# Token selection, attention and experts: roots by Ln and Exp, and a rearranged head

## The edit

The inverse roots of layer norm and lengths in the attention, and that of the first chunk in front of the experts, become Ln and Exp on ScalarE and one Newton round on VectorE. Lengths are scaled by 2^40 ahead of Ln and back behind it. The first layer of the distance table becomes one ScalarE activation with a scale per row instead of matmuls, and the reversed table is read out of the same result backwards. Weights come turned and with their biases from the host, so their transposes and copies go. The products of images 0 and 1 with the score weights move from GpSimd to VectorE, the zeroing of kT from GpSimd to ScalarE. x is loaded first, and the order of the head's work changes on VectorE, ScalarE and TensorE.

```diff
-NORMED = 1 + RSQRT
-LENGTHS = 3 + RSQRT
+NORMED = 4
+LENGTHS = 6
+NEWTON = 3
+LENBIG = 2.0 ** 40
 # sync
+            for b in range(2):
+                sp.dma_start(X[:, b, :, 0:C], x_v[b, :, :, :]).then_inc(x_loaded[b], 16)
             sp.dma_start(flip16[:, :, :], shifts).then_inc(flip_loaded, 16)
-            sp.dma_start(wscore[:, :], score_proj.rearrange("f o -> o f").broadcast_to([TP, C])).then_inc(c_wscore, 16)
-            for b in range(B):
+            for b in range(2, B):
...
-            for half in range(2):
-                sp.dma_start(w_raw[:, half, :], qkv_w[half * META:(half + 1) * META, :]).then_inc(c_qkvw, 16)
+            sp.dma_start(w_qkv[:, :], w_qkv_t).then_inc(c_qkvw, 16)
...
 # gpsimd
-            for b in range(B):
+            for b in range(2, B):
...
-            nc.gpsimd.memset(kT[:, :, :, :, :].bitcast(f32), 0.0).then_inc(const_pool, 1)
 # scalar
+            act.dma_start(wscore[:, :], score_proj.rearrange("f o -> o f").broadcast_to([TP, C])).then_inc(c_wscore, 16)
+            act.dma_start(m1[:, :], mlp1).then_inc(c_m1, 16)
+            act.dma_start(rel[:, :], rel_log.rearrange("(o n) -> o n", o=1).broadcast_to([META, REL])).then_inc(c_rel, 16)
+            nc.scalar.preload_act_table_set(EXP_LN)
...
+            nc.scalar.activation(zeroed, ident[:, 0:1].broadcast_to(list(zeroed.shape)), ACT.Copy,
+                                 scale=0.0).then_inc(keys_zeroed, 1)
+            act.wait_ge(c_rel, 16)
+            act.wait_ge(m1_bias, 1)
+            nc.scalar.activation(hid[:, :], rel[:, :], ACT.Relu, bias=m1b[:, :], scale=m1[:, 1:2]).then_inc(const_act, 1)
-            for r in range(2):
-                act.wait_ge(const_pe, r + 1)
-                nc.scalar.activation(hid[:, r * REL:(r + 1) * REL], s2[0:META, 512 * r:512 * r + REL], ACT.Relu,
-                                     bias=m1b[:, :]).then_inc(const_act, 1)
...
+            def token_root(g):
+                t = slice(2 * GROUPS[g][0], 2 * GROUPS[g][0] + kept(g))
+                act.wait_ge(ln_steps, NORMED * g + 1)
+                nc.scalar.activation(ln_l[:, t], ln_v[:, t], ACT.Ln).then_inc(ln_root, 1)
+                act.wait_ge(ln_root, 2 * g + 1)
+                nc.scalar.activation(ln_y[:, t], ln_l[:, t], ACT.Exp, scale=-0.5).then_inc(ln_root, 1)
...
+            token_root(0)
             gathered_tokens(1)
-            act.wait_ge(const_pe, 8)
-            nc.scalar.activation(w_qkv[0:C, 0:2 * META], MB[0:C, 0:2 * META], ACT.Copy).then_inc(const_act, 1)
-            nc.scalar.activation(w_proj[0:C, :], MB[0:C, 192:192 + C], ACT.Copy).then_inc(const_act, 1)
-            nc.scalar.activation(b1c[:, :], MB[:, 256:256 + E], ACT.Copy).then_inc(const_act, 1)
             normed_tokens(0)
+            token_root(1)
             queries_keys_values(0)
...
+            length_root(0)
...
             gathered_tokens(2)
+            length_root(1)
...
-            for u in range(3):
-                exps(0, u)
+            exps(0, 0)
+            token_root(2)
+            exps(0, 1)
+            exps(0, 2)
...
             queries_keys_values(3)
+            length_root(2)
...
+                if u == 6:
+                    norm_root(0)
...
+            nc.scalar.preload_act_table(ACT.Gelu)
 # vector
-            sum_score(0)
-            sum_score(1)
+            dve.wait_ge(c_m1, 16)
+            nc.vector.scalar_tensor_tensor(m1b[:, :], m1[:, 0:1], 0.0, m1[:, 2:3], ALU.mult, ALU.add).then_inc(m1_bias, 1)
+            dve.wait_ge(c_wscore, 16)
+            for b in range(2):
+                dve.wait_ge(x_loaded[b], 16)
+                nc.vector.tensor_tensor(prod[:, b, :, :], X[:, b, :, 0:C],
+                                        wscore[:, :].rearrange("p (o f) -> p o f", o=1).broadcast_to([TP, TC, C]),
+                                        ALU.mult).then_inc(own_products, 1)
+                sum_score(b)
...
-            sum_score(2)
-            sum_score(3)
+            dve.wait_ge(const_act, 3)
+            nc.vector.tensor_copy(dist16[:, 0, 1:1 + REL], dist[:, :]).then_inc(const_dve, 1)
             for i in range(3):
                 gate_step(0, i)
             moments(0)
-            for n in range(NORMED):
+            ln_step(0, 0)
+            sum_score(2)
+            sum_score(3)
+            for n in range(1, NORMED):
                 ln_step(0, n)
-                if n % 3 == 1 and n < 3 * TC:
-                    rank_column(2, n // 3)
             normalise(0)
...
 # tensor
-            keep_awake(7, ident)
+            keep_awake(10, ident)
             pe.wait_ge(const_pool, 8)
             pe.wait_ge(const_dve, 1)
             scores_row(0)
-            pe.wait_ge(c_rel, 16)
-            pe.wait_ge(c_m1t, 16)
-            for r in range(2):
-                mm(s2[0:META, 512 * r:512 * r + REL], m1t[:, :], rel[:, r * REL:(r + 1) * REL], start=True,
-                   stop=True).then_inc(const_pe, 1)
-                if r == 0:
-                    scores_row(1)
+            pe.wait_ge(c_m2, 32)
+            pe.wait_ge(const_act, 2)
+            mm(MB[0:H, 0:REL], m2t[:, :], hid[:, :], start=True, stop=True).then_inc(const_pe, 1)
+            scores_row(1)
             gather(0)
+            keep_awake(12)
+            scores_row(2)
             gather(1)
-            for r in range(2):
-                nc.tensor.transpose(MB[0:C, r * META:(r + 1) * META], w_raw[:, r, :], ident[0:META, 0:META]).then_inc(const_pe, 1)
-            nc.tensor.transpose(MB[0:C, 192:192 + C], wp_raw[:, :], ident[0:C, 0:C]).then_inc(const_pe, 1)
-            nc.tensor.transpose(MB[:, 256:256 + E], b1raw[:, :], ident[0:E, 0:E]).then_inc(const_pe, 1)
-            keep_awake(30)
+            keep_awake(20)
             transpose_tokens(0)
-            keep_awake(10)
+            keep_awake(8)
             queries_keys_values(0)
             keep_awake(12)
             gather(2)
             scores_row(3)
-            keep_awake(26)
+            keep_awake(10)
             transpose_tokens(1)
-            keep_awake(10)
+            keep_awake(6)
             queries_keys_values(1)
```

More of the change, by code:

```diff
@@ L56, in root @@
 def root(c):
-    return RSQRT
+    return RSQRT if c else NEWTON
 def chunk_tiles(c):
@@ L71, in normed @@
 def normed(c):
-    return sum(4 * tiles(k) + 3 + RSQRT for k in range(c))
+    return sum(4 * tiles(k) + 3 + root(k) for k in range(c))
 def passed(eng, sem, value):
@@ L85, in held, with audio_tower @@
     eng.sem_inc(spare, 1)
-def audio_tower(nc, x, score_proj, qkv_w, qkv_b, proj_w, proj_b, logit_scale, mlp1_w, mlp1_b,
-                mlp2_w, mlp2_b, gamma, beta, Wr, br, W1, b1, W2, b2, rel_log, shifts, dist_rows, out):
+def audio_tower(nc, x, score_proj, w_qkv_t, w_proj_t, logit_scale, mlp1, mlp2_t, mlp2_b,
+                gamma, beta, Wr, br, W1_t, b1_t, W2_t, b2, rel_log, shifts, dist_rows, out):
     f32, f16, i32 = mybir.dt.float32, mybir.dt.float16, mybir.dt.int32
@@ L154, in audio_tower @@
         len_v = sb("len_v", [HALF, B, 4 * H])
-        len_i = sb("len_i", [HALF, B, 4 * H], i32)
+        len_l = sb("len_l", [HALF, B, 4 * H])
+        len_s = sb("len_s", [HALF, B, 4 * H])
         len_y = sb("len_y", [HALF, B, 4 * H])
@@ L195, in audio_tower @@
         n_t = sb("n_t", [HALF, MAXTILES])
+        n_l = sb("n_l", [HALF, MAXTILES])
         n_x = sb("n_x", [HALF, MAXTILES, C])
@@ L234, in audio_tower @@
         qkv_at = (s2[:, 0:512], s2[:, 512:1024], MA, MA)
+        part_of = MB[0:H, 0:REL]
+        reversed_dist = bass.AP(part_of.tensor, part_of.offset + REL - 1, [part_of.ap[0], [-1, REL]])
         layer1 = (MC, s1[:, 0:512], s2[:, 1536:2048], s2[:, 512:1024])
@@ L237, in audio_tower @@
         last_half = s2[:, 512:1024]
[L239 to L245, removed]
@@ L246, in audio_tower @@
-        S = {n: sem(n) for n in names}
[L247 to L253, removed]
+        names = """c_wscore c_qkvw c_projw c_projb c_ls c_rel c_m2 c_moe c_moe2 const_pool const_dve
+            const_act const_pe experts_ready flip_loaded dist_stored q_loaded k_loaded products
+            score ranks_row rank_done onehot_done gathered sel_out qT1_out gate_steps ln_steps
+            xn_done xnT_ready xnT_out qkv_ready qkv_out len_steps qn_done stack_hi stack_lo t1_ready
+            t1_out v_done s1_ready neg_max t2_ready t2_out s2_ready exp_done pv_done oT_out to_ready
+            on_done onT_ready onT_out pr_ready h_done norm_steps xsT_ready xsT_out lg_ready gates0
+            gates1 gates2 th_done h_ready gelu_done y_ready y_read y_sum y_out h_copied y_last
+            out_done half_ready half_weighed ln_root len_root n_root m1_bias c_m1 own_products
+            keys_zeroed spare""".split()
@@ new lines, in audio_tower @@
+        S = {n: sem(n) for n in names}
+        (c_wscore, c_qkvw, c_projw, c_projb, c_ls, c_rel, c_m2, c_moe, c_moe2, const_pool,
+         const_dve, const_act, const_pe, experts_ready, flip_loaded, dist_stored, q_loaded,
```

(153 more changed lines are left out.)

62 lines of the change are left out of this document (20 added, 42 removed).

## The program it belongs to

```python
def tower(x):                                        # x: 32 x 375 x 64
    scores = x @ score_proj
    top_idx = top_k(scores, 187)                     # in order of score
    h = take(x, top_idx) * sigmoid(take(scores, top_idx))
    t = layernorm(h)                                 # (x - m) / sqrt(v + 1e-5)
    q, k, v = split(t @ qkv_w.T + qkv_b)             # 8 heads of 8
    qn, kn = q / max(|q|, 1e-12), k / max(|k|, 1e-12)
    attn = qn @ kn.T * exp(min(logit_scale, log 100))
    rel = sign(i - j) * log1p(|i - j|)               # first coordinate is 0
    bias = (relu(rel @ mlp1_w.T + mlp1_b) @ mlp2_w.T + mlp2_b)
    h = h + softmax(attn + bias) @ v @ proj_w.T + proj_b
    t = layernorm(h) * gamma + beta
    logits = t @ Wr + br                             # top 2 of 8 experts, softmax weights
    return h + sum(w_e * (gelu(t @ W1[e] + b1[e]) @ W2[e] + b2[e]))
```

## Baseline

| | |
|---|---|
| median of 3 runs | 117.04 us (116.85 to 117.09) |
| profiled execution, its own time | 115.78 us |
| its span, slowest core (all cores) | 114.0 us (112.4 to 114.0) |
| busy TensorE, VectorE, ScalarE, GpSimd | 98.0, 90.9, 50.0, 30.5 us |
| granted TensorE clock, mean of each core | 0.913 to 0.999 of full |

### Profiler output for the unedited kernel

One profiled execution on the slowest core, in us unless ns is written; L12 is line 12 of the kernel. 1 busy time (PEld: TensorE's weight loads), 2 busy tenths in 40 slices (PEclk: granted clock), 3 DMA queues, 4 the chain that ended last, 5 costly groups with the idle time before them and its releaser, 6 DMA issues. The chain is left out here.

```text
span 114.0 us, 2521 instructions; the slowest of 8 cores (112.4 to 114.0 us)
## 1 busy us (share of the span) xinstructions
PE 98.0 (86%) x871; PEld 71.4 (63%) x871; DVE 90.9 (80%) x371; ACT 50.0 (44%) x133; POOL 30.5 (27%) x63
## 2 busy tenths in 40 slices
PE   2919999999686979788899899998999999999950
PEld 2814554899584656554378346864785688888840
DVE  4727958995979999667973875798979989999992
ACT  4101132312167316843179216542778956537230
POOL 7983090000040000400013950000000006668720
PEclk9999999999999999999999999999999999999995
DMA  1341700003893000000000000000000000000000
GB/s 25 46 94 29 178 9 0 3 12 60 156 152 51 0 0 3 3 0 0 6 0 0 0 6 0 0 0 0 6 0 3 0 6 0 8 8 17 15 10 17
DMA packets 8220, 2.63 MB, mean 23 GB/s; under 512 B 5531, under 2 KB 8196, under 8 KB 8208
## 3 DMA queue, kind: packets, MB, share of 16 engines
q1 hardware_dynamic: 7098, 2.47, 11.6%
q10 hardware_dynamic: 1110, 0.01, 0.6%
HBM read 2.27 MB, written 0.21 MB: 22 GB/s over the span
## 5 line engine op out<-in xcount | busy, mean ns | idle before, releaser
L742 DVE TENSOR_REDUCE stack<-s 94x2 f16<-94x374 f32 x32 | 17.0, 546 | 3.5 <-PE s L1115 3.2
L451 ACT ACTIVATE P<-s 94x376 f32<-94x376 f32 (+1 forms) x32 | 15.1, 476 | 6.9 <-PE s L1143 6.8
L377 POOL TENSOR_TENSOR yw<-yw 94x256 f32<-94x256 f32 (+2 forms) x18 | 9.1, 504 | 30.8 <-DVE yw L853 29.9
L1140 PE MATMUL s<-bias_k,flip 96*94 96x376 f16 (+1 forms) x64 | 15.9, 329 | 1.5 <-ACT qT L444 0.7
L1241 PE MATMUL s<-ident 128*128 128x128 f16 (+1 forms) x142 | 14.3, 261 | 2.3 <-POOL ident L320 2.3
L1241 PEld LDWEIGHTS s<-ident 128*128 128x128 f16 (+1 forms) x142 | 12.8, 132 | 3.2 <-POOL ident L320 2.3
L351 POOL TENSOR_TENSOR stack<-qn,stack 94x128 f16<-94x128 f32 x8 | 3.2, 424 | 41.9 <-ACT stack L426 41.9
L1113 PE MATMUL s<-bias_q,flip 96*94 96x374 f16 x32 | 11.0, 342 | 3.0 <-DVE stack L742 1.8
L498 ACT ACTIVATE hT<-s,b1c 128x188 f32<-128x188 f32 x32 | 11.2, 418 | 3.1 <-PE s L1207 2.9
L1143 PE MATMUL s<-qT,kT 128*94 128x188 f16 (+1 forms) x64 | 10.4, 243 | 0.0
L1115 PE MATMUL s<-kT,qT 128*94 128x374 f16 x32 | 10.3, 323 | 0.0
(11 more groups left out here) (174 smaller groups left out, 190.6 us busy)
## 6 DMA issues: line engine op xcount, KB each, us to landing
w1raw<-in_L_ffn_W_dram SPq DMA_DIRECT2D x2, 256.0 KB
bias_k<-dist_rows_dram SPq DMA_DIRECT2D x2, 212.2 KB, 8.1
bias_q<-dist_rows_dram SPq DMA_DIRECT2D x1, 421.5 KB, 7.3
X<-in_x_dram SPq DMA_DIRECT2D x4, 93.8 KB
w<-in_L_ffn_W_dram SPq DMA_DIRECT2D x1, 256.0 KB
out_dram<-yo SPq DMA_DIRECT2D x4, 23.5 KB
out_dram<-yo SPq DMA_DIRECT2D x4, 23.2 KB
flip<-shifts_dram SPq DMA_DIRECT2D x1, 52.9 KB, 1.9
```

The source lines that it names most:

```text
L377: nc.gpsimd.tensor_tensor(yw[:, m, 0:half, :], yw[:, m, 0:half, :], yw[:, m, half:2 * half, :], ALU.add).then_inc(y_sum, 1)
L451: nc.scalar.activation(P[0:rows, pair, 2 * k:2 * k + 2, :].rearrange("p j l -> p (j l)"), s2[0:rows, 512 * k:512 * k + 2 * LQ], ACT.Exp, s ...
L742: nc.vector.tensor_reduce(stack[:, b, half, 0, 2 * j:2 * j + 2, 24:25], s1[0:HALF, 512 * (n % 2):512 * (n % 2) + 2 * NSEL].rearrange("p (h ...
L1140: mm(s2[0:rows, at:at + 2 * LQ].rearrange("p (h l) -> p h l", h=2), flip16[:, r, 0:rows], bias_k[:, h0:h0 + 2, shear + r:shear + r + LQ], ...
```

## Timing with the edit

Run time went down by 5.8%.

The changed kernel takes 110.39 us (median of four runs, 109.75 to 111.19), against 117.06 for the kernel before in the same runs. The ratio is 0.9425, with a 95% interval of 0.9314 to 0.9536. The profiled execution took 109.75 us, with a span of 108.0 us on its slowest core, core 5, and 106.2 to 108.0 over all.

What follows compares the result with a forecast made beforehand. One long dependent chain to the first row maximum was taken to bound the head, with no engine full. Its gains, less give-backs, made 5.7 us; later effects were 0.3 each way: 117.0 - 5.7 = 111.3 us, range 109.3 to 113.8.

Steps and rivals of the forecast that it cites:

- First scores: Start of the head: x loaded first and product on VectorE bring the reduction 1.5 us sooner; TensorE's start leaves about 1.
- Gate: Head, before layer norm: moving GpSimd's key zeroing and two score sums out of the tiny addition's way gains 2 us.
- Root of group 0: First layer norm root in the head: Ln, Exp and three steps, about 1.3 us, bring xn 2 us sooner.
- Length root: Head lengths, behind xn and ahead of the first row maximum: the shorter root gains about 1.2 us.
- The table's bound: Second bound on the first maximum: distance table's store starts near 20.4 us, so the bias arrives near 29.3.
- Behind the first maximum: Dense stages after the head: 0.3 us gained by fewer VectorE steps, 0.3 lost to roots queued behind exponentials.
- The forecast way to a slower kernel: Roots wait behind exponentials in ScalarE's fixed order and starved TensorE loses more than the head gained: 117.8 us; slower 0.04.

## Afterwards

### Why the prediction was right, and which of its steps failed

**The outcome.** The change was forecast to bring 117.0 to 111.3 us through a shorter head, with nothing behind it. It brought 110.39 us. The main cause is as forecast, a shorter head: the matmul of the first row maximum starts 5.4 us sooner on the median of the eight cores (34.58 to 29.18), and 5.7 was predicted; on the slowest core it is 4.7, since x came late there. Of the 6.5 us that the median span lost, 3.3 are there before the first variance of layer norm, where no root is involved: 1.2 by the first rank and 2.1 in the gather and gate. With every root put back and TensorE kept busy as before, the kernel took 113.15 us, and its span from that variance on was 2.5 us longer than the changed kernel's. So the roots carry 2.5 us. The remaining 0.7 us show at the turn, TensorE's transpose of the first normalised tokens xn: it comes 5.26 us behind the variance in the changed kernel, also with every root put back, and 6.04 in the kernel before. By the traces that part is TensorE's own list.

**The sum.** The three terms for scores, gate and first root, 1 + 2 + 2, make 5.0 us, where the prediction wrote 5.5 for xn. Behind xn it went from 5.5 by 1.2 more to 5.7, so it gave back about 1.0 us that it did not itemise. That the total came out close is in part luck: a term that is not on the path stood against this lump, and a gain of 1.1 us behind the head was set at nothing.

**First scores, about 1 us left of 1.5.** Right on the median core: the sum comes 1.39 us sooner and the first rank 1.20. It fails on the slowest core, where x arrives only at 7.77 us and the sum starts 0.5 us later than before. The prediction took x's arrival from an execution in which GpSimd's memset hid it on all eight cores; in another execution with the same loads and memset x came too late for that on three of four cores.

**Gate, 2 us.** From first rank to variance it is 9.23 us before and 7.10 after, so 2.1: the size is right, the reason is half of it. Between first gather and variance it is 5.45 us before and 4.37 after. That is the tiny addition: before, it took 1.29 to 2.10 us and ended within 0.03 us of GpSimd's zeroing of the keys on every core, and after the change it takes 0.22 to 0.53. The two score sums were not in its way, for VectorE stood idle 0.5 to 1.3 us between them and the addition. The Trainium skill, page "SBUF — State Buffer", section "SBUF: two separate sides", calls the port pair that VectorE and GpSimd share an exclusive lock, held for the whole instruction against a VectorE instruction in a two-port mode; the common end of the two agrees with that, but no trace here shows the mode, and no run put the zeroing back alone. The other 1.06 us come earlier, between first rank and first gather (3.79 to 2.73): before, the fp32 matmuls of the distance network's first layer stood in TensorE's list ahead of that gather. The prediction had not priced them. These shares are read from the two traces, not tried one by one.

**Root of group 0, 2 us on the path.** This step failed. The root did shrink, from 3.55 to 1.25 us behind the variance, but xn was then ready at 16.8 us and turned at 20.3. With that root alone put back, xn came 1.46 us later and the turn not at all (3.99 us behind the gather of image 1, against 4.00); only the distance table's store moved, by 0.3 us. With fourteen more waking products the turn came 1.1 us later. So TensorE's own list sets the turn. Of the 3.9 us by which the turn moved, 2.35 are there when the gather of image 1 starts, and from there to the turn it is 4.00 us where each core had 5.6 to 6.05 before, with no weights to transpose and twenty waking products for thirty. In the kernel before xn was ready 1.4 to 2.2 us ahead of the turn; only when 18 of its waking products were left out did xn become the last to arrive.

**Length root, 1.2 us.** Measured 1.45: from the squares to the scaled heads qn 3.72 us before and 2.27 after, and 3.72 again with every root put back. This root is on the path. The Trainium skill, page "ScalarE: Activation LUTs", section "Table sets: the hidden batching unit", lists a set that has both exp and ln. The trace agrees: the pairs of Ln and Exp (0.20 us each for layer norm) stand with no table load between them, and the only two loads are those at 2.20 us and ahead of the first Gelu.

**The table's bound, store near 20.4, bias near 29.3.** The store is right, at 20.66 us. The landing is right for the slow cores only: bias_q lands at 26.4 to 29.9 us, 28.3 on the median core, where the first maximum starts 0.7 us later and the keys set it. With the table stored 2.2 us sooner the first maximum did not move from the variance (14.07 us against 14.09). The table was the last to arrive on two cores of the changed kernel, by 0.2 us at most, and on two with the root of group 0 put back.

**Behind the first maximum, 0.3 gained and 0.3 lost.** Mis-sized. It is +1.1 us (5.4 at the first maximum, 6.5 at the end), all of it gained by the attention output of image 2: 0.4 us in the eight maxima of image 0, 0.3 to the attention output of image 0, 0.45 to that of image 2. It comes from the roots: from the first maximum to the end it is 79.06 us before, 77.89 after, and 79.05 with every root put back and TensorE kept busy. Only the totals agree there, since the steps that were put back stand at other places than before. The forecast way to a slower kernel, roots waiting behind exponentials, costs at most 0.53 us of VectorE's idle time at one place on any core. On the slowest:

```profile
38.58 0.20 ACT L438 ACTIVATE ln_y<-ln_l 94x4 f32<-94x4 f32 x1
...
38.81 0.16 DVE L724 SCALAR_TENSOR_TENSOR ln_t<-ln_y 94x4 f32<-94x4 f32 x1 [0.52 <-ACT ln_y L438]
```

**What was not priced at all: TensorE's rate.** A short root also keeps TensorE from standing idle. With every root put back and only 10 and 6 waking products around the second turn, as in the changed kernel, TensorE waited 1.8 to 1.9 us there. On seven of eight cores its granted clock was then 0.50 to 0.63 of full from 28 to 32 us, and the kernel took 114.14 us. With 26 and 10 products the wait was 1.0 us on the median core, the clock stayed at 1.00 on all eight, the span from the variance was 1.3 us shorter and the kernel took 113.15. One core kept its full rate in spite of the wait, and the gather that is slow with the clock is slow on one core of the changed kernel too: the wait makes the fall likely, not certain. The Trainium skill, page "TensorE: Matmul & The Clock Gate", section "What's actually happening", has half rate as the default that activity lifts; the traces agree, with 0.50 to 0.63 behind the longer wait on seven cores and 1.00 behind the shorter one on all. In the changed kernel the wait at that place is 0.4 to 0.5 us with the 10 and 6 products: the short roots are what allows so few of them.

### What to carry to other kernels

When a step on one engine gets shorter, look up in the trace when its consumer's engine reaches the instruction that reads it: here a tile was ready 3.5 us before TensorE's list came to it, so making it ready 1.5 us later moved nothing there, and what moved the turn was work taken out of that list or done earlier in it. Filler products that keep TensorE at its rate and the waits they fill have to be sized together; fewer of them without the shorter wait cost 1.3 us of span here, and taking 18 out of the kernel before gave back more than half of the 1.85 us that this freed. With eight cores, measure a stage on each core from an event behind the first loads and take the median of these differences, for the chance arrival of an input is larger than many effects.

### What the runs showed of the hardware

- The arrival of the same 94 KB of x, issued at 0.8 us, scatters between cores of one execution: the first sum that needs it starts between 5.81 and 8.16 us, and in other runs of kernels with the same loads up to 9.31. Loads that nothing hides bring their scatter into the time. The 421 KB of bias_q, in the changed kernel, land 4.6 to 6.8 us behind their issue, by core.
- TensorE's rate shows twice, in the clock's record and in durations: with every root put back, the same twelve fp32 gather matmuls take 2.15 to 2.18 us where the granted clock is 0.50 to 0.63, and 1.21 where it is 1.00. The two need not agree: in the kernel before, core 7 has a granted clock of 1.00 from 16 to 24 us while such a gather takes 2.18 us. Which of the two is right there stays open.
- Small steps of VectorE that depend on each other follow at 0.19 us (starts at 17.11, 17.30 and 17.49 us on the slowest core), and at about 0.11 us when two independent roots are interleaved (24.36, 24.47, 24.58 on core 0 with every root put back), so interleaving had already taken nearly half of the cost of the old roots where two ran at once.
